# Two layers of a graph transformer: edges over 128 partitions, weights stored behind the gathered rows, and smaller places for the last experts

### What is the reference?

```python
# N = 1250 nodes, D = 512, H = 8 heads, E = 40000 edges (src, dst)
xn = _layernorm(x)
x = x + gat(xn, edge_index) + linear_attention(xn)      # layer 0
x = x + moe_top1(_layernorm(x))                         # 8 experts, F = 512
...
# gat: the sums over edges, by destination
w = ea / jnp.maximum(denom[dst], 1e-16)
out = jax.ops.segment_sum(w[:, :, None] * x_l[src], dst, num_segments=n)
...
# layer 1: convolution over edges, random-feature attention, then top-2 experts
logits = flat @ router_w.T
topk_vals, topk_idx = jax.lax.top_k(logits, K)          # K = 2, hidden width 1024
topk_w = jax.nn.softmax(topk_vals, axis=-1)
g = jnp.einsum('sd,edh->esh', flat, w_gate)
u = jnp.einsum('sd,edh->esh', flat, w_up)
y = jnp.einsum('esh,ehd->esd', jax.nn.silu(g) * u, w_down)
out = jnp.einsum('esd,se->sd', y, dense_w)
```

### Which lines change?

Edges lie over all 128 partitions: 313 columns instead of 320 for the plain edges, 323 instead of 330 with the self edges. 40000 edges make 625 for two partitions; the halves overlap in one column, whose double is sent to a void in front of the records. The ranking has 65 batches instead of 66. The shares of the sends move between stages. In the sums, ScalarE copies the weights behind the gathered rows, and two products of 260 columns replace those of 512 and 8. For the last experts, the places shrink from 3200 to 2817, all go by load, and the zero fill of the rows is issued in the convolution.

```diff
+PAIR = 2 * E // P
+ER = -(-PAIR // 2)
-T0, T1N = ER + N // TR, ER
-SENT_WHILE_RANKING = 130
+SENT0, T1N = ER + -(-N // P), ER
+T0 = -(-SENT0 // BATCH) * BATCH
+SENT_WHILE_RANKING = 150
...
+def halves(v, cols=slice(0, ER)):
+    lo, hi = cols.start, cols.stop
+    pairs = v.rearrange("(k s) -> k s", s=PAIR) if len(v.shape) == 1 else v.rearrange("(k s) c -> k s c", s=PAIR)
+    return ((slice(0, P // 2), pairs[:, lo:hi]), (slice(P // 2, P), pairs[:, PAIR - ER + lo:PAIR - ER + hi]))
...
+                o.link(nc.vector.memset(key[P // 2:P, 0:1], float(N)))
...
+                    if n in (0, n_batches - 1):
+                        o.link(nc.vector.tensor_scalar(place_f[:], place_f[:], m.iota_col[:, 0:1], None, ALU.max))
...
             # edge_sums, ScalarE
                     nc.scalar.copy(wts_p[n % 2], wts[:, g]).then_inc(wts_put, 1)
+                    rows.arrived(act, n)
+                    nc.scalar.copy(rows.rows(n)[:, :, D:W], wts[:, g].rearrange("p (q h) -> p q h", q=Q)).then_inc(behind, 1)
...
             # edge_sums, TensorE
+                    pe.wait_ge(behind, n + 1)
                     for q in range(Q):
-                        nc.tensor.matmul(sum_p[b][0:TR, 0:D], hot[:, b, q], rows.rows(n)[:, q, 0:D], start=(q == 0),
-                                         stop=(q == Q - 1))
-                        last = nc.tensor.matmul(sum_p[b][0:TR, D:W], hot[:, b, q], wts[:, g, q * H:(q + 1) * H],
-                                                start=(q == 0), stop=(q == Q - 1))
+                        for k in range(2):
+                            last = nc.tensor.matmul(sum_p[b][0:TR, k * 512:k * 512 + half], hot[:, b, q],
+                                                    rows.rows(n)[:, q, k * half:(k + 1) * half], start=(q == 0), stop=(q == Q - 1))
...
-CAPS = {1: [256, 256, 256, 224, 192, 192, 160, 128], 2: [512, 512, 448, 384, 360, 336, 324, 324]}
+CAPS = {1: [256, 256, 256, 224, 192, 192, 160, 128], 2: [512, 400, 366, 336, 324, 312, 303, 264]}
...
+class ClearedRows:
+    def __init__(self, nc, name, K):
+        self.slots = sum(CAPS[K])
+        self.lines = -(-self.slots // P)
+        self.dram = nc.dram_tensor(f"{name}_rows", [self.lines * P + K * N, D], F32).ap()
+        self.zeroed = nc.alloc_semaphore(f"{name}_rows_zeroed")
+
+    def clear(self, sp, zeros):
+        sp.dma_start(self.dram[0:self.lines * P, :].rearrange("(p s) (k d) -> p (s k) d", p=P, k=2),
+                     mid(zeros, 1, 2 * self.lines)).then_inc(self.zeroed, 16)
...
-                load_weights(sp, 0, 0)
+                if fixed_first:
+                    load_weights(sp, 0, 0)
+                else:
+                    sp.wait_ge(turns_made, 1)
+                    load_weights(sp, nc.sync.value_load(turn_i[0:1, 0:1], min_val=0, max_val=n_exp - 1), 0)
...
-                o.mark(nc.vector.memset(tie_r[:, 0:1], FIXED_FIRST))
-                o.settle()
+                if fixed_first:
+                    o.link(nc.vector.memset(tie_r[:, 0:1], FIXED_FIRST))
...
             # conv_edges, SyncE
                 sp.dma_start(recs[:, FIRST:G1], by_group[:, FIRST:G1]).then_inc(loaded, 16)
+                coming_rows.clear(sp, zeros[:].bitcast(F32))
...
-            lo, mid0, mid1, hi = SENT_WHILE_RANKING, SENT_WHILE_RANKING + 10, T0 - 55, T0
+            lo, mid0, mid1, hi = SENT_WHILE_RANKING, SENT_WHILE_RANKING + 12, SENT0 - 45, SENT0
-                              i["edge_attr_20"], route0, share1(0, 54))
+                              i["edge_attr_20"], route0, share1(0, 50))
-                                         F1 ** -0.5, T1, share1(143, 153))
+                                         F1 ** -0.5, T1, share1(147, 157))
-                    mixture(nc, m, "moe0", 0, False, [i["L0_ffn_W1"]], i["L0_ffn_W2"], route0, (share1(54, 63), share1(63, 143)),
+                    mixture(nc, m, "moe0", 0, False, [i["L0_ffn_W1"]], i["L0_ffn_W2"], route0, (share1(50, 57), share1(57, 147)),
-                    attention(nc, m, "mix1", *w1, share1(153, ER), held=held,
+                    attention(nc, m, "mix1", *w1, share1(157, ER), held=held,
```

More of the change, by code:

```diff
@@ L158, in _, with __init__ @@
                 o.mark(nc.vector.tensor_scalar(m.above[:], m.iota_row[:], m.iota_col[:, 0:1], None, ALU.is_gt))
+def halves(v, cols=slice(0, ER)):
+    lo, hi = cols.start, cols.stop
+    pairs = v.rearrange("(k s) -> k s", s=PAIR) if len(v.shape) == 1 else v.rearrange("(k s) c -> k s c", s=PAIR)
+    return ((slice(0, P // 2), pairs[:, lo:hi]), (slice(P // 2, P), pairs[:, PAIR - ER + lo:PAIR - ER + hi]))
 class Scatter:
-    def __init__(self, nc, name, recs, place, dram):
+    def __init__(self, nc, name, recs, place, dram, columns):
         self.nc, self.recs, self.place, self.dram = nc, recs, place, dram
         self.landed = [nc.alloc_semaphore(f"{name}_landed{b}") for b in range(2)]
-        self.columns = recs.shape[1]
+        self.columns = columns
     def send(self, pool, lo, hi):
@@ L188, in sort_edges @@
     n_batches = T // BATCH
-    CH = 6
+    CH = 5
     NCHUNK = n_batches // CH
@@ L192, in sort_edges @@
     with Stage(nc, "sort") as s:
[L193 to L201, removed]
-        hist = s.sb("hist", [TR, NT])
[L203 to L207, removed]
+        key_i = s.sb("key_i", [P, T], I32)
+        other_i = s.sb("other_i", [P, T], I32)
+        key = s.sb("key", [P, T])
+        tile_of = s.sb("tile_of", [P, T])
+        row_b = s.sb("row_b", [P, T], BF16)
+        tile_hot = s.sb("tile_hot", [P, T, NT], BF16)
+        row_hot = s.sb("row_hot", [P, T, TR], BF16)
+        row_hot_t = s.sb("row_hot_t", [TR, 2, BATCH, P], BF16)
+        before = s.sb("before", [P, 2, BATCH, P], BF16)
+        hist = s.sb("hist", [TR, NT])
+        sizes_i = s.sb("sizes_i", [P, NT], I32)
+        sizes = s.sb("sizes", [P, NT])
+        zrow = s.sb("zrow", [P, NT])
+        starts = s.sb("starts", [P, NT])
+        base = s.sb("base", [P, NT])
         g_iota_i = s.sb("g_iota_i", [1, G0], I32)
@@ L247, in _ @@
             def _(sp):
[L248 to L251, removed]
+                for part, edges in halves(dst):
+                    sp.dma_start(key_i[part, 0:ER], edges).then_inc(keys_in, 16)
+                for part, edges in halves(src):
+                    sp.dma_start(other_i[part, 0:ER], edges).then_inc(others_in, 16)
+                    sp.dma_start(src_i[part], edges).then_inc(others_in, 16)
                 sp.wait_ge(pads_made, 1)
@@ L281, in tiles, with padded_sizes @@
                     o.link(nc.vector.tensor_scalar(out, out, -WHOLE, None, ALU.add))
[L283 to L289, removed]
+                def padded_sizes(of, n, o):
+                    o.link(nc.vector.tensor_scalar(sizes[0:n], of, float(GROUP - 1), None, ALU.add))
+                    o.link(nc.vector.tensor_copy(sizes_i[0:n], sizes[0:n]))
+                    o.link(nc.vector.tensor_scalar(sizes_i[0:n], sizes_i[0:n], 9, None, ALU.arith_shift_right))
+                    o.link(nc.vector.tensor_copy(sizes[0:n], sizes_i[0:n]))
+                    o.link(nc.vector.tensor_tensor_scan(starts[0:n], sizes[0:n], zrow[0:n], 0.0, ALU.add, ALU.add))
+                    o.link(nc.vector.tensor_tensor(starts[0:n], starts[0:n], sizes[0:n], ALU.subtract))
                 def group_tiles(tile_row, groups, o):
@@ L329, in _ @@
                 dve.wait_ge(sums_done, 1)
-                padded_sizes(sums_p[:, 1], o)
-                o.link(nc.vector.scalar_tensor_tensor(out=base[:], in0=starts[:], scalar=float(GROUP), in1=sums_p[:, 0],
+                padded_sizes(sums_p[0:TR, 1], TR, o)
+                first = base[0:TR]
+                o.link(nc.vector.scalar_tensor_tensor(out=first, in0=starts[0:TR], scalar=float(GROUP), in1=sums_p[0:TR, 0],
                                                       op0=ALU.mult, op1=ALU.add))
-                o.link(nc.vector.tensor_copy(snap[:, 1, BATCH, 0], base[:]))
-                nc.vector.tensor_tensor(snap[:, 1, BATCH, 1], base[:], snap[:, 1, BATCH, 0],
+                o.link(nc.vector.tensor_scalar(first, first, float(P), None, ALU.add))
+                o.link(nc.vector.tensor_copy(snap[:, 1, BATCH, 0], first))
+                nc.vector.tensor_tensor(snap[:, 1, BATCH, 1], first, snap[:, 1, BATCH, 0],
                                         ALU.subtract).then_inc(snap_split, 1)
@@ L380, in by_tile @@
                         dve.wait_ge(tiles_summed, 1)
-                        padded_sizes(sums_p[:, 3], o1)
+                        padded_sizes(sums_p[:, 3], P, o1)
                         o1.link(nc.vector.scalar_tensor_tensor(out=base[:], in0=starts[:], scalar=float(GROUP),
                                                                in1=sums_p[:, 2], op0=ALU.mult, op1=ALU.add))
-                        o1.link(nc.vector.tensor_scalar(base[:], base[:], -1.0, None, ALU.add))
+                        o1.link(nc.vector.tensor_scalar(base[:], base[:], P - 1.0, None, ALU.add))
                     elif n == 26:
```

(75 more changed lines are left out.)

93 lines of the change are left out of this document (48 added, 45 removed).

### What does the profiler show before the change?

The page is one execution under the profiler, slowest core; times in us unless marked ns, Lnnn a source line. Parts: engine busy times, 40 slices in busy tenths (PEclk is TensorE's granted clock), DMA queues, the critical chain, the costliest instruction groups (busy, mean ns, idle before and its releaser), DMA issues. The chain is left out here.

```text
span 3928.0 us, 42398 instructions
## 1 busy us (share of the span) xinstructions
PE 3346.3 (85%) x12635; PEld 1865.5 (47%) x12636; DVE 2234.4 (57%) x3266; ACT 1547.0 (39%) x4448; POOL 2012.8 (51%) x1871
## 2 busy tenths in 40 slices
PE   7888987999919999546795899999999973999994
PEld 7885433444405554434673344444444442445552
DVE  7762255999958877611313788888888831010111
ACT  3121105999920010211320777777777751000000
POOL 2777776777646777766677444444444402000002
PEclk9998998999959999678897999999999995999997
DMA  3002027888857777266211433333333406222422
GB/s 88 3 3 45 3 49 204 243 237 239 207 137 214 224 213 212 50 199 208 41 10 20 133 96 93 90 95 96 91 91 96 93 8 248 104 92 81 158 78 86
DMA packets 230715, 459.60 MB, mean 117 GB/s; under 512 B 93166, under 2 KB 103494, under 8 KB 230298
## 3 DMA queue, kind: packets, MB, share of 16 engines
q0 software_dynamic: 119360, 302.91, 29.6%
q1 hardware_dynamic: 108569, 150.40, 11.8%
q10 hardware_dynamic: 2624, 4.26, 0.3%
HBM read 408.05 MB, written 48.61 MB: 116 GB/s over the span
## 5 line engine op out<-in xcount | busy, mean ns | idle before, releaser
L2827 PE MATMUL edges_sum_p<-edges_msg,edges_hot 128*125 128x512 f32 x1408 | 627.4, 599 | 1.6 <-DVE all_XT L2685 1.6
L171 POOL DMA_INDIRECT rec<-sent_recs,sent_place x330 | 401.7, 1217 | 186.3 <-issue 101.4
L2625 POOL DMA_INDIRECT edges_rows_g<-T,edges_idx x352 | 410.7, 1167 | 153.2 <-issue 84.0
L171 POOL DMA_INDIRECT rec<-sent_recs,all_place x320 | 389.6, 1217 | 135.7 <-issue 105.6
L2827 PEld LDWEIGHTS edges_sum_p<-edges_msg,edges_hot 128*125 128x125 f32 x1408 | 257.2, 187 | 310.7 <-issue 300.3
L2161 PE MATMUL moe_up_p<-moe_xt,moe_W 128*128 128x512 f32 (+10 forms) x1280 | 395.8, 471 | 5.6 <-ACT moe_hid L2200 4.0
L2814 PE MATMUL edges_w_p<-filters_wf,edges_ht 128*128 128x512 f32 x704 | 320.3, 598 | 4.2 <-ACT edges_w_p L2755 4.2
L1503 POOL DMA_INDIRECT gat_xl<-XL,all_recs x264 | 260.9, 988 | 122.5 <-issue 78.9
L2743 ACT ACTIVATE edges_msg<-edges_msg,edges_recs 128x128 f32<-128x128 f32 x1056 | 317.7, 387 | 3.4 <-DVE edges_msg L2674 3.4
L2161 PEld LDWEIGHTS moe_up_p<-moe_xt,moe_W 128*128 128x128 f32 x1280 | 240.7, 193 | 163.4 <-issue 89.9
L2324 POOL DMA_INDIRECT all_XN<-moe_y,moe_all_fetch x10 | 12.0, 1196 | 573.2 <-issue 573.2
(11 more groups left out here) (493 smaller groups left out, 6491.6 us busy)
## 6 DMA issues: line engine op xcount, KB each, us to landing
moe_W<-in_L_ffn_W SPq DMA_DIRECT2D x16, 1024.0 KB, 8.6
moe_W<-in_L_ffn_w_gate SPq DMA_DIRECT2D x8, 2048.0 KB, 7.9
moe_W<-in_L_ffn_w_up SPq DMA_DIRECT2D x8, 2048.0 KB, 13.5
moe_W<-in_L_ffn_w_down SPq DMA_DIRECT2D x8, 2048.0 KB, 18.5
scores_rows_r<-scores_rows SPq DMA_DIRECT2D x14, 750.0 KB
moe_rows<-moe_zeros SPq DMA_DIRECT2D x1, 6400.0 KB
edges_rows_g<-T,edges_idx POOLq DMA_INDIRECT x352, 3.7
rec<-sent_recs,sent_place POOLq DMA_INDIRECT x330, 2.6
```

Source lines behind the costliest of these rows:

```text
L171: self.nc.gpsimd.indirect_dma_start(out=self.dram[:, :], out_offset=IndirectOffsetOnAxis(ap=self.place[:, j:j + 1], axis=0), in_=self.recs ...
L2625: nc.gpsimd.indirect_dma_start(out=rows_g[:, b, q, :], out_offset=None, in_=table[:, :], in_offset=IndirectOffsetOnAxis(ap=idx[:, b, q:q + ...
L2827: last = nc.tensor.matmul(sum_p[0:TR, part * 512:(part + 1) * 512], hot[:, b, q], msg[:, b, q, F1 + part * 512:F1 + (part + 1) * 512], sta ...
```

### What were the times without the change?

| what | us |
|---|---|
| median of 3 runs | 3934.43 (3931.31 to 3937.4) |
| the profiled execution | 3929.83 |
| its span | 3928.0 |
| ranking and first sends, to the barrier | about 281 |
| first attention | 300 to 507 |
| node table, with the last 55 sends of the first table | 507 to about 591 |
| sums over edges, with 54 sends of the second | 1182 to 1675 (GpSimd's end) |
| second attention, with the last 167 sends | 1897 to 2152 |
| last experts, from the routing | 3261 to 3881 |

### What happened to the run time?

Run time went down by 3.0%.

The changed kernel takes 3,814.52 us (3,811.08 to 3,818.89), the one before 3,934.11 us beside it: a ratio of 0.9696, 95% interval 0.968 to 0.9713. The profiled execution took 3,815.68 us, its span is 3,813.9 us.

A forecast was written before the change was run, and what follows sets the result against it. GpSimd and TensorE were taken to end the touched stages in turn, shorter sends paying only where they end one. Terms 36 + 19 + 4 + 3 + 48 + 6 - 1 = 115 us took 3,934 to 3,819 us, 8 in 10 within 3,797 to 3,842.

The forecast's parts named there:

- The second attention: Second attention: 167 sends become 156, 249 us become 195, so the compute ends the stage; minus 36 us.
- The last experts: Last experts: 2,817 slots take 41 us less, one row tile less 7 more, no scatter wait for the zero fill 6.
- the strongest way to slower: Last experts: a load passes its smaller place, dense experts run behind sparse ones; about 1,750 us added, near 5,570.
- The sums with their tail: Sums: about 8 us of buffer wait and a shorter last group come back; minus 19 us with the tail of sends.
- The ranking: Ranking: one batch fewer, gaining 3 us.
- The convolution: Convolution: the zero fill moves in, where DMA engines have room; perhaps 1 us back.
- The node table: Node table: gains 4 us, with sends 0.24 us cheaper each where they end a stage.

### Why was the prediction right in its sum and wrong in two terms?

The forecast was 3,819 us with 3,797 to 3,842; 3,814.5 was measured, after 3,934.1. The main cause is as it was put: the kernel's stages end with whichever of GpSimd and TensorE is last, and the change took from each where it was last. Of the 114.3 us between the two traces 55.3 come from less work of TensorE in the last experts (with 6.5 of them from the earlier zero fill), and 33.9 from shorter sends of GpSimd, which no longer end the second attention.

**The second attention, forecast 36 us, measured 33.9.** A send of 125 records held GpSimd for 1,217 ns on average, one of 128 for 983 to 1,000 ns, so that the sends end before the compute. With three dummy records in each send of the old kernel, and nothing else changed, the stage fell from 267.5 to 233.0 us and the whole kernel to 3,886.6 us. The kernel before took 3,938.1 us beside it, so that about 51 us of the change's 120 come from the longer records alone.

**The last experts, forecast 54 us (41 for gate and up, 7 for a row tile, 6 for the fill), measured 55.3.** The busy time of the gate and up products fell from 345.3 to 304.4 us. With the old 3,200 places put back the stage took 47.9 us more and the kernel 3,861.3 us. In traces with the same code for it the stage differs by up to 4 us, so the fit to within 1.3 us is in part chance. No expert passed its smaller place: the stage shows no dense experts, and so the strongest way to slower did not come.

**The sums with their tail, forecast 19 us, measured 18.6.** The tail of sends behind the logits gave 12.1 us and the loop 6.5. With the weights in one product apart again the loop took 5.8 us more: GpSimd's gathers at 5.0 us a group paced it before and after, and the faster products mainly cut the one wait for a buffer from 13.7 to 6.4 us. The prediction counted 0.22 us of TensorE for each quarter group. The products of a whole group went from 4.3 to 3.7 us, so a quarter gave 0.14: the 8-column product is 0.22 us long (215 ns), but begins before the one ahead of it ends. The miss cost the sum little, since TensorE did not pace the loop.

**The ranking, forecast 3 us, measured 10.6: this term was mis-sized, because its mechanism was missed.** The prediction counted one batch fewer of unchanged length. But a batch fell from 3.12 to 2.33 us, since two of the one-hot operands that TensorE loads as weights there now have 128 columns instead of 125: the loads for the ranks fell from 230 to 113 ns, those for the comparison from 221 to 133 (bf16). With only that width changed in the kernel with the dummy records, and edges still on 125 partitions, the batch took 2.32 us and the kernel 34.1 us less. The Trainium skill, "TensorE: Matmul & The Clock Gate", section "Weight-path perf modes — Fast Weight Load (FWL) and DoubleRow", says that the fast weight load "is on when the number of weights is 128 and the input dtype is not FP32" (here quoted in part). By that rule these bf16 loads should drop and no fp32 load should, and the trace agrees: a bf16 load of 125 columns stays at 230 ns in the same window, and of the fp32 loads in the convolution's edges those of 125 columns (`edges_hot`) take 187 ns and those of 128 (`edges_ht`) 193.

Most of this gain, 37.8 of some 47 us, was then lost again to a new end of the stage. The ranking's compute ends at 233 us instead of 281, but the 150 sends, which start at 68 us and lie 1.27 us apart at best, last until 267. With 110 sends there instead of 150 and the other 40 in the first attention, where GpSimd had been idle for 58.5 us, the kernel takes 3,777.8 us. The step that failed is the belief that the ranking would go on to end this stage.

**The convolution, forecast 1 us lost, measured 8.9 lost.** Of it, 4.0 us lie in the edges and come from the zero fill, which runs beside the record loads and the first gathers (in the first 62 us DMA share 0.78 against 0.58 without it, 251 against 168 GB/s, and 128 products of TensorE against 143). With the fill back in its old place the edges took 1,010.7 us, as before the change (1,010.5), and the kernel 3,817.1 us, a difference within the spread of the runs. So by the stages the move is worth 6.5 minus 3.8 us, not 6 minus 1. The other 4.9 us lie in the nodes' part, and no run ties them to a part of the change: the same code took 84.4 to 88.0 us in the three traces without the change's fill and places, and 84.2 to 89.3 in the five of the changed kernel and its variants.

The two misses have opposite signs, 7.6 us more in the ranking and 7.9 us less in the convolution, so that the sum came nearer than its terms: that was luck.

**The node table, forecast 4 us, measured 1.7.** Its sends were already not the last to end: before the change the last one left GpSimd at 591.0 us, and VectorE's last piece of the stage ended at 592.4. What could be saved was VectorE's wait behind that piece, which fell from 1.95 to 0.55 us.

### What carries over to other kernels?

Where side work of another engine is spread over stages, write down for each stage when the side work and the main work end; a cheaper side job pays only where it ends the stage, and after any change the shares have to be set again (here 36.7 us for one constant). Fill bf16 weights up to 128 columns and scatters up to 128 records, even with zeros and dummies. And give a stage's unchanged work a second look when its shapes change by a few per cent: a step in cost can lie at the full width.

### What did the hardware show that was not expected?

A scatter of 128 records holds GpSimd for 0.96 us (median), one of 125 for 1.19 (the sends of the kernel before). The experts' scatters, which still carry 125 rows, stay at 1.19 us beside the shorter sends in the same trace, although their rows of 2,048 bytes are far longer than the records of 104.

```profile
L180 POOL DMA_INDIRECT rec<-sent_recs,all_place x313: 956/962/1529, 1569.7 to 2062.7; - x157
```

```profile
L2151 POOL DMA_INDIRECT moe_rows<-all_XN,moe_send x30: 1177/1186/1220, 1659.7 to 3244.7; - x30
```

(Minimum, median and maximum in ns, of the changed kernel.) The Trainium skill, "DMA: Bandwidth & Descriptors", section "Why a DMA increments its semaphore by 16 and not by 1", states that a DMA uses the largest number of engines up to 16 that divides the slowest dimension of both of its access patterns, and gives 16 for a tile of 128 partitions. Whether GpSimd's time follows from that no run here shows; why 125 records cost more than 128 stays open.

The nodes' part of the convolution varies by 5 us, and its longest cases go with the lowest granted clock: 84.2 to 85.8 us at a mean of 0.80 to 0.82 (five traces), 87.8 and 88.0 at 0.77, 89.3 at 0.75. Its slow stretch before and after the change, the same 133 products:

```profile
3210.00:3245.00 35.00, 21.55 (x133) 18.61 (x131) 11.20 (x31) 23.24 (x34) 0.00 (x0) 0.85 0.00 0
```

```profile
3146.00:3186.00 40.00, 26.81 (x133) 22.38 (x131) 11.34 (x32) 23.24 (x34) 0.00 (x0) 0.70 0.00 0
```

The mean granted clock is 0.85 of 2.4 GHz in the one and 0.70 in the other, so more of the second ran at the 1.2 GHz level; TensorE was busy with them for 21.6 and 26.8 us and waited in between on VectorE (12.0 and 11.8 us). A single trace's difference of 5 us in such a stage need not be an effect of the change.
